# Filler products on TensorE at the opening of the experts: seven zeroed ones for three real ones, and four more among the first expert's products

**Profile.** How to read it: one execution, slowest core, us unless ns; L and a number is a source line. 1 busy time by engine, 2 the same in 40 slices (tenths; PEclk the granted TensorE clock), 3 DMA queues, 4 the chain that set the end, 5 groups by cost and what they waited for, 6 DMA issues and landing times.

```text
span 246.8 us, 5172 instructions; the slowest of 8 cores (243.1 to 246.8 us)
## 1 busy us (share of the span) xinstructions
PE 233.7 (95%) x1453; PEld 177.5 (72%) x1453; DVE 149.9 (61%) x513; ACT 160.8 (65%) x545; POOL 95.0 (39%) x117
## 2 busy tenths in 40 slices
PE   8999999999999899998999899998999987989996
PEld 3578556977579565986569575895669755869995
DVE  2045479745995379854997359954797553445332
ACT  2187269956998569964999559975799565631110
POOL 4044069500994049700893029900595010000000
PEclk9999999999999999999999999999999999998888
DMA  6999999999243000700016000420000000000000
GB/s 118 231 275 308 298 355 336 333 331 313 103 139 139 0 3 0 235 23 3 3 35 220 3 0 3 142 115 0 3 4 0 3 0 0 5 0 0 3 0 11
DMA packets 5998, 25.23 MB, mean 102 GB/s; under 512 B 828, under 2 KB 2172, under 8 KB 5330
## 3 DMA queue, kind: packets, MB, share of 16 engines
q1 hardware_dynamic: 5458, 24.29, 31.0%
q10 hardware_dynamic: 512, 0.61, 1.2%
HBM read 24.83 MB, written 0.07 MB: 101 GB/s over the span
## 4 chain that ended last, share of the span: by engine, by line
PE 39%; issue 36%; POOL 12%; DVE 11%; ACT 0%; POOLq 0%; DVEq 0%
PE ps L709 7%; POOL rnorm L937 6%; PE ps L568 5%; PE ps L462 4%; POOL rot_cos L930 4%; PE ps L719 3%; PE ps L537 3%; PE ps L608 3%; PE ps L513 3%; DVE rot_sin L1036 2%; DVE turned L1060 2%; PE ps L585 2%; POOL rstd L922 2%; PE ps L642 2%; DVE row_min L1071 1%
## 5 line engine op out<-in xcount | busy, mean ns | idle before, releaser
L937 POOL TENSOR_TENSOR rnorm<-sumsq,minus_half 128x4 f32<-128x4 f32 x48 | 51.2, 1068 | 33.5 <-DVE sumsq L1043 33.0
L832 ACT ACTIVATE probs<-ps,row_min 128x128 f32<-128x128 f32 (+1 forms) x128 | 37.8, 363 | 1.5 <-DVE row_min L1071 1.3
L1071 DVE TENSOR_REDUCE row_min<-ps 128x2 f32<-128x256 f32 (+1 forms) x64 | 25.1, 393 | 16.7 <-PE ps L568 14.2
L922 POOL TENSOR_TENSOR rstd<-moments,minus_half 128x1 f32<-128x1 f32 x10 | 5.6, 556 | 76.7 <-DVE moments L1113 48.9
L568 PE MATMUL ps<-keys_t,queries_t 128*128 128x256 f32 x96 | 31.0, 405 | 0.0
L930 POOL TENSOR_TENSOR rot_cos<-rot_cos,rot_sin 128x256 f32<-128x256 f32 x42 | 30.4, 729 | 0.0
L462 PE MATMUL ps<-warm 128*128 128x512 bf16 x90 | 27.2, 416 | 1.2 <-DVE warm L1207 1.2
L513 PE MATMUL ps<-wqkv,x_shift_t 128*128 128x256 f32 x96 | 26.7, 380 | 0.2 <-DVE half_gate L1010 0.2
L822 ACT ACTIVATE keys_t<-ps 64x128 f32<-64x128 f32 x96 | 25.8, 269 | 0.6
L608 PE MATMUL ps<-values,probs_t 128*128 128x65 f32 x192 | 25.7, 267 | 0.0
L608 PEld LDWEIGHTS ps<-values,probs_t 128*128 128x128 f32 x192 | 25.2, 191 | 0.6
(11 more groups left out here) (149 smaller groups left out, 424.6 us busy)
## 6 DMA issues: line engine op xcount, KB each, us to landing
wqkv<-in_wqkv SPq DMA_DIRECT2D x5, 1536.0 KB, 28.6
wqkv<-in_experts SPq DMA_DIRECT2D x8, 768.0 KB, 6.9
wo_w<-in_wo_w SPq DMA_DIRECT2D x6, 853.0 KB, 16.8
wqkv<-in_wqkv SPq DMA_DIRECT2D x2, 512.0 KB, 13.3
w_full<-in_w_full SPq DMA_DIRECT2D x6, 128.0 KB, 26.3
row<-in_row SPq DMA_DIRECT2D x1, 578.0 KB, 11.9
wkv_a<-in_wkv_a SPq DMA_DIRECT2D x2, 256.0 KB, 5.2
wqo_a<-in_wqo_a ACTq DMA_DIRECT2D x2, 256.0 KB, 9.0
```

What stands on the lines that cost most here:

```text
L832: act.activation(probs[:, n % 2, h, 0:keys], found, ACT.Exp, bias=row_min[:, n % 2, h:h + 1], scale=-1.0).then_inc(p_sb, 1)
L937: pool.tensor_tensor(rnorm[:, m % 2], sumsq[:, m % 2], minus_half[:], ALU.pow).then_inc(rn_sb, 1)
L1071: dve.tensor_reduce(row_min[:, n % 2], found, AX.X, ALU.min).then_inc(mn_sb, 1)
```

**Old kernel.**

| what | value |
|---|---|
| median of three runs | 248.47 us (248.68, 246.0, 248.47) |
| profiled execution: its time, span of its slowest core | 248.58 us, 246.8 us (core 4) |
| spans of cores 0 to 7 | 246.5, 246.2, 243.8, 243.1, 246.8, 246.0, 246.1, 246.5 us |
| mean granted clock of cores 0 to 7 | 0.982, 0.983, 0.993, 1.0, 0.983, 0.983, 0.983, 0.983 |
| TensorE: products, weight loads | 233.7 us (95%), 177.5 us (72%) |
| VectorE, ScalarE, GpSimd | 149.9 us (61%), 160.8 us (65%), 95.0 us (39%) |

**Task.**

```python
def _L1_ffn_ref(x, gate, experts_w1, experts_w2, experts_w3):
    routing_weights, selected = top_k(einsum('bsh,he->bse', x, gate), 2)
    tok_w = einsum('bsk,bske->bse', softmax(routing_weights), onehot(selected))
    g = einsum('bsh,ehi->ebsi', x, experts_w1)       # E = 8, 128 -> 512
    u = einsum('bsh,ehi->ebsi', x, experts_w3)
    eo = einsum('ebsi,eih->ebsh', silu(g) * u, experts_w2)
    return einsum('ebsh,bse->bsh', eo, tok_w)
...
x = x + tanh(g_ffn[1]) * _L1_ffn_ref(layernorm(x), ...)
```

**Modification.** Ahead of the last transposition the two calls' worth of real products (512 and 256 columns) becomes seven zeroed ones of 512 columns. In the first expert, each of the four weight blocks of the gate half is followed by one zeroed product of 512 columns, written to bank PT. Nothing else differs.

```diff
 WARM = {"start": 9, "keys": 8, "queries": 5, "values": 2, "drain": 2, "residual": 2, "norm": 3, "gelu": 2, "second_norm": 11,
-        "second_queries": 1}
-BUSY = {"first_norm": (512, 512), "first_layer": (256,), "expert_norm": (512, 256)}
+        "second_queries": 1, "expert_norm": 7, "first_expert": (1, 1, 1, 1, 0, 0, 0, 0)}
+BUSY = {"first_norm": (512, 512), "first_layer": (256,)}
...
-            def keep_warm(place, bank=PV):
+            def keep_warm(place, bank=PV, g=None):
 
-                for _ in range(WARM[place]):
+                for _ in range(WARM[place] if g is None else WARM[place][g]):
                     pe.matmul(ps[:, bank, :], warm16[:, 0:P], warm16[:], start=True, stop=True)
...
                             mm = pe.matmul(ps[:, 2 * j + e % 2, c * P:c * P + P], experts_w[:, e, at:at + P], x_t[:],
                                            start=True, stop=True)
+                            if e == 0:
+                                keep_warm("first_expert", PT, 4 * j + c)
                         mm.then_inc(done, 1)
...
             attention(LAST)
-            keep_busy("expert_norm")
+            keep_warm("expert_norm")
             transpose_tokens(LAST + 1, normed, ln_out, LN_E + 1)
```

**Outcome.** The edit saved 0.61% of the run time.

Over 14 executions each, the kernel took 247.38 us (median) against 248.67 us before. The ratio of the comparable executions is 0.9939, with a 95% interval of 0.9914 to 0.9964: 0.6% faster. Single executions in which a core or a die was disturbed are left out of every ratio here. The forecast was 249.0 us, a small loss. Of the executions that the ratio rests on, 9 of 12 of the kernel before took 248.15 to 249.1 us; of the changed kernel all ten took 246.3 to 247.87 us, and none of the ten has two cores of a pair (0 and 1, 2 and 3, 4 and 5, 6 and 7) with a mean clock under 0.99.

A forecast was written before the change was run, and what follows sets the result against it. TensorE was taken to bound the experts: 248.47 + 0.84 = 249.3 us, less perhaps 0.2 us for the later clock fall, about 249.1 us. Likeliest 249.0 us, range 245.3 to 249.6 us.

The forecast's parts named there:

- The path: Last normalisation and experts: TensorE bounds the experts without a wait; fillers ahead stay under the wait for normed, nothing moves.
- The price of the four products: In the first expert: four more products of 0.21 us on an engine that never idles, +0.84 us on the path.
- The step that failed: In the experts: the clock's fall to 0.81 mostly shifts by the inserted products' length, giving back perhaps 0.2 us.
- the rival: At the experts' opening: a softer start keeps all cores at full clock, 245.6 us; faster by over 1% given 0.36.

**Why the prediction was wrong.**

**The path.** The prediction said that TensorE bounds the experts' stage without a wait, and that fillers ahead of the last transposition end under the wait for the normalisation. Both held. In the profile of the changed kernel TensorE still waits 0.51 us for the normalised tokens (0.72 us before), and with the fillers ahead exchanged alone, cores at full clock took 243.3 us against 243.2 us.

**The price of the four products.** Forecast: 4 x 0.21 = 0.84 us straight on the path. Measured: 20.59 us against 19.74 us from the first expert product to the last way down, so 0.85 us. With the four products alone the kernel was slower than before, ratio 1.0027 (1.0008 to 1.0046), on a chip where the old kernel kept its clock.

**The step that failed.** The prediction knew of a fall of the granted clock to 0.81 in the experts' stage and expected the change "mostly to shift the fall by about the length of the inserted products", since "the twenty microseconds behind are as dense as ever". It gave that term 0.2 us; where the fall is gone, the runs show 3.2 us. The profile of the changed kernel has no fall at all: all eight cores ran the experts at 1.00, six of eight at 0.81 before. The some 20 us of real products behind the fillers are as dense as they were, and do not bring it about. Cores 2 and 3 of the old profile had shown as much: they ran the whole stage, no thinner than the others', at full clock. So dense products alone are not enough for a fall, and the prediction had the row for that before it (core 3 at 0.98, its tail included) and read it as the price of the fall only. The measured 247.38 us lies inside the stated range of 245.3 to 249.6 us, but that says nothing for the shift: the range reached down to the sum of the rival.

**The cause of the outcome.** The changed kernel is 0.6% faster because on the chip of the first measurement the clock mostly fell to 0.81 in the experts with the old kernel and not with the changed one, and that is worth more than the four products cost. Where a core falls, the changed kernel saves it 3.2 us and charges it 0.85 us: -2.3 us. In the profiled executions that and 0.3 us of a later start give the 2.0 us between the spans of 246.8 and 244.8 us. Where nothing falls, only the charge is left: on a chip where 31 executions of the old kernel showed no fall (median 246.31 us), kernels with the four products inside or in a batch were 0.3 to 0.5% slower. The measured ratio of 0.9939 (0.9914 to 0.9964) mixes the two, mostly the first: of the 12 executions of the old kernel that it rests on, 9 took 248.15 to 249.1 us, while none of the 23 used on the chip without falls took more than 247.56 us. The profiled execution of the old kernel, 248.58 us, shows the fall; for those 9 no clock is on record, and that they fell too is read from their times. For the changed kernel the clocks are on record: all ten executions that the ratio rests on are without a pair under 0.99. Nine of 12 against none of ten is more than chance would readily give.

**The rival.** The prediction's strongest other side, that a softer opening keeps all cores at full clock, names what the profile and the ten executions show. Its reason, that the steepness of the load of real data sets off the fall, no run shows. Its sum of 248.5 - 3.7 + 0.84 = 245.6 us was below the 246.57 us of the profiled execution: the 3.7 us was the difference of two spans and held 0.5 us by which core 4 opened its experts later than core 3 (219.33 against 218.82 us). Compared over the same products the fall costs 3.2 us. The rest is the slowest core of the changed kernel, which enters late after 4 us at a clock of 0.57.

**What stays open.** Which of the two parts, the zeroed products ahead of the last transposition or the four among the first expert's, keeps the clock up was not settled. On the chips of the later runs the old kernel hardly fell, and no pair of cores did in six executions that opened the experts six times each. As the chip of the first measurement is not on record, and each chip was measured at one time only, it is open too whether the chip or the time makes that difference. Against the fillers ahead as a sufficient cause stands one observation: without real products ahead and without any inside, one execution of twelve (248.68 us) had cores 2 and 3 at mean clocks of 0.976 and 0.983. On one later chip three of seven executions of the old kernel fell, and none of four of the whole change beside them. That is in favour of the whole change, weakly, as four are few, and silent on its parts. Nor is the changed kernel free of pairs at a low clock: in two of its 14 executions on the first chip (265.85 and 265.04 us) one pair stood at 0.857 and 0.863. What lowers the clock there was not traced. Whether zeroed data matters, or only the added time, was tried (four real products in place of the zeroed ones, no fall in 10 executions) on a chip where nothing fell, and so is open as well.

**How deep and how wide.** The Trainium skill, page "TensorE: Matmul & The Clock Gate", Part 1, states that a peak-current limiter holds the clock at 13/16 "while the load lasts" and "takes the whole die". The depth agrees: 0.81. That it holds for as long as the load lasts agrees with the old profile, where 0.81 lasted to the last product. The whole die does not agree: cores 0 and 1 fell while 2 and 3 of the same die ran at 1.00. That zeroed operands don't trip it, as the page states, is what the change may lean on; no run here shows it.

**What to carry to other kernels.**

When identical cores run the same stage at different granted clocks, the reduced clock is not a given of that stage: read the undisturbed core as the proof that full clock is possible, and give its time a chance as large as the traces bear out. Price such a fall over the same products on both cores (here 3.2 us), not as a difference of spans (3.7 us), and charge the remedy (here four more products, 0.85 us) to every execution, since where nothing falls it is a plain loss. Measure on more than one chip, and look for the fall itself, in the clocks of pairs of cores, rather than in the median.

**What was unexpected of the hardware.**

- In the one profile that shows it, the fall to 0.81 came in pairs of cores (0 and 1, 4 and 5, 6 and 7), 4.4 to 5.0 us after each core's first expert product, and left the pair beside them on the same die (2 and 3) at 1.00. Later executions show single pairs at a mean clock of 0.983.
- The same kernel fell on the first chip (six of eight cores in the profile, median 248.67 us), in three of seven executions on another, and in none of 31 on a third (246.31 us).
- A stage of 19.7 us of back-to-back real products (20.6 us with the four fillers) ran at full clock in the profiles of all later runs, also when it ran six times in one execution with 6.6 us of zeroed products and a normalisation between. The only exceptions are one core in each of two profiles that came into the stage at 0.50 or 0.57 and was at 1.00 soon after.
- A real float32 product of 128 columns and a zeroed bfloat16 one of 512 columns each shift what follows by 0.22 us.
